# Reordering the TensorE and ScalarE programs in the last attention's pipeline

**Profiler page.** How to read it: one execution, slowest core, us unless ns; L and a number is a source line. 1 busy time by engine, 2 the same in 40 slices (tenths; PEclk the granted TensorE clock), 3 DMA queues, 4 the chain that set the end, 5 groups by cost and what they waited for, 6 DMA issues and landing times. The chain is left out here.

```text
span 1494.9 us, 43565 instructions
## 1 busy us (share of the span) xinstructions
PE 1287.4 (86%) x17135; PEld 1099.4 (74%) x17143; DVE 1013.0 (68%) x2619; ACT 890.3 (60%) x2064; POOL 568.8 (38%) x553
## 2 busy tenths in 40 slices
PE   7999999979999997997279985899946878887994
PEld 6888999967888895886135553799925766787994
DVE  8798898764434234997967778655469897663445
ACT  5666666643445454997646644566625667525884
POOL 3343333320000002332356650666266343453662
PEclk9999999999999999999589997999978899798997
DMA  6511100049994000440000001122122110012335
GB/s 205 190 35 29 38 23 3 3 75 150 159 173 42 1 2 20 137 127 5 0 22 20 21 3 57 52 74 71 54 65 54 34 41 31 31 34 69 96 88 187
DMA packets 148825, 94.13 MB, mean 63 GB/s; under 512 B 56240, under 2 KB 136624, under 8 KB 148112
## 3 DMA queue, kind: packets, MB, share of 16 engines
q1 hardware_dynamic: 139984, 73.51, 23.1%
q0 software_dynamic: 8640, 17.84, 4.0%
HBM read 51.32 MB, written 39.99 MB: 61 GB/s over the span
## 5 line engine op out<-in xcount | busy, mean ns | idle before, releaser
L1756 POOL DMA_INDIRECT moe_x_rows<-moe_rows,moe_source x71 | 85.6, 1206 | 84.7 <-DVE moe_source L1848 50.0
L439 POOL TENSOR_TENSOR wide_probs<-wide_probs,wide_key_mask 128x512 f32<-128x512 f32 x44 | 64.5, 1486 | 116.1 <-ACT wide_probs L623 116.1
L919 POOL TENSOR_TENSOR attn_col_bd<-attn_col_t,group_mask_sb 128x1024 f32<-128x1024 f32 x32 | 60.6, 1895 | 106.6 <-ACT attn_row_t L1150 106.6
L2464 DVE TENSOR_TENSOR moe_hidden<-banks,moe_gate 128x256 f32<-128x256 f32 x103 | 43.2, 423 | 83.7 <-ACT moe_gate L2661 82.1
L889 POOL MEMSET attn_v_bd<- 128x576 f32 x2 | 1.2, 615 | 250.9 <-POOLq L168 250.9
L2273 POOL DMA_INDIRECT moe_results<-moe_y_rows,moe_until_blocks x71 | 68.8, 969 | 50.3 <-issue 29.7
L2076 POOL DMA_INDIRECT moe_rows<-moe_xhat,moe_slot x64 | 62.2, 972 | 65.7 <-DVE moe_slot L2401 46.7
L3280 ACT ACTIVATE moe_router<-banks,moe_rb_sb 128x512 f32<-128x512 f32 x64 | 41.5, 689 | 63.1 <-PE banks L3413 45.4
L2226 POOL DMA_INDIRECT moe_until_blocks<-moe_results,moe_slot x64 | 60.8, 950 | 43.5 <-POOLq L168 25.5
L2885 PE MATMUL banks<-moe_xb_t,moe_until_blocks 128*128 128x128 f32 x568 | 75.0, 275 | 0.0
L2885 PEld LDWEIGHTS banks<-moe_xb_t,moe_until_blocks 128*128 128x128 f32 x568 | 69.0, 192 | 0.0
(11 more groups left out here) (464 smaller groups left out, 4319.2 us busy)
## 6 DMA issues: line engine op xcount, KB each, us to landing
moe_rows<-route_empty_sb SPq DMA_DIRECT2D x8, 2624.0 KB, 23.0
attn_ctx<-in_ctx_t SPq DMA_DIRECT2D x48, 128.0 KB, 2.1
moe_until_blocks<-moe_rows SPq DMA_DIRECT2D x71, 66.0 KB, 1.9
moe_pack_sb<-in_moe_pack SPq DMA_DIRECT2D x8, 578.0 KB, 3.9
moe_results<-moe_y_rows SPq DMA_DIRECT2D x71, 64.0 KB, 1.5
moe_w_sb<-in_moe_w SPq DMA_DIRECT2D x2, 2048.0 KB, 7.2
moe_until_back<-moe_results SPq DMA_DIRECT2D x16, 256.0 KB, 5.7
moe_pack_sb<-in_moe_pack SPq DMA_DIRECT2D x9, 384.0 KB, 4.5
```

The costliest lines, as they stand in the source:

```text
L439: nc.gpsimd.tensor_tensor(some, some, keys, ALU.mult).then_inc(masked, 1)
L919: nc.gpsimd.tensor_tensor(col_bd[:], col_t[u.parity][:].unsqueeze(1).to_broadcast(shape), w["group_mask"][:].unsqueeze(2).to_broadcast(sha ...
L1756: nc.gpsimd.indirect_dma_start(x_rows[b % GATHERS][:], None, rows, bass.IndirectOffsetOnAxis(ap=source[:, b:b + 1], axis=0)).then_inc(gath ...
L2464: nc.vector.tensor_tensor(hidden[m % DEEP][:].rearrange("p f t -> p (f t)"), hid_bank[m % DEEP][:, hid_cols:2 * hid_cols], gate[m % DEEP][ ...
```

**Timings so far.**

- time, median of 3 runs: 1500.97 us (1500.56 to 1504.05)
- the profiled execution's own time: 1496.69 us
- its span in the profile: 1494.9 us
- value products (`attend`) of the last attention, first and last start: 1122.1 to 1300.7 us
- stretch 1140 to 1290 us: TensorE matmuls busy: 121.61 us of 150
- the same stretch: VectorE busy: 129.81 us
- the same stretch: ScalarE busy: 98.42 us
- the same stretch: granted TensorE clock: 0.92 of full speed
- `heads_back` of steps 9, 10, 11, 12 start at: 1190.53, 1202.24, 1212.75, 1226.13 us

**Computes.**

```python
def _L3_xattn_ref(q, kv, q_w, q_b, k_w, k_b, v_w, v_b, o_w, o_b):
    h, c = (NUM_HEADS, HEAD_DIM)          # 16, 8
    qh = (q @ q_w.T + q_b).reshape(b, nq, h, c).transpose(0, 2, 1, 3)
    kh = (kv @ k_w.T + k_b).reshape(b, nkv, h, c).transpose(0, 2, 1, 3)
    vh = (kv @ v_w.T + v_b).reshape(b, nkv, h, c).transpose(0, 2, 1, 3)
    attn = jnp.einsum('bhqc,bhkc->bhqk', qh, kh) * SCALE
    attn = jax.nn.softmax(attn, axis=-1)
    out = jnp.einsum('bhqk,bhkc->bhqc', attn, vh)
    out = out.transpose(0, 2, 1, 3).reshape(b, nq, h * c)
    return out @ o_w.T + o_b
...
x = x + _L3_xattn_ref(_layernorm(x, axis=-1), ctx_1024, ...)
x = x + _L3_ffn_ref(_layernorm(x, axis=-1), ...)   # logits = x @ router_w.T + bias, top 2 of 8
```

**Modification.** No operation is added or removed. On ScalarE, `take_probs` of the second tile moves up behind that of the first, and `row` moves ahead of the copy of the values into `v_bd`. On TensorE, `probs_back` of the second tile moves ahead of `project`; `attend` of the second tile and `make_logits` move ahead of `values` and `scores`; `rows_back` moves ahead of `rank`.

```diff
--- before.py
+++ after.py
@@ -2679,6 +2679,7 @@
                                                  ACT.Exp, scale=scale).then_inc(pt_taken, 1)
                     if inside(c):
                         take_probs(0)
+                        take_probs(1)
                     if inside(p):
                         act.wait_ge(projected, p + 1)
                         if p >= 2:
@@ -2700,8 +2701,11 @@
                             ins = nc.scalar.activation(xhat[s % 2][:, t], core.x[:, at], ACT.Identity, bias=shift[:, at:at + 1],
                                                        scale=core.rstd[:, at:at + 1])
                         ins.then_inc(xhat_ready, 1)
-                    if inside(c):
-                        take_probs(1)
+                    if 0 <= s - 6 < 12:
+                        row(s - 6)
+                    if s == 18:
+                        row(12)
+                        row(13)
                     if inside(b):
                         act.wait_ge(v_made, b + 1)
                         if b >= 2:
@@ -2714,11 +2718,8 @@
                                                  p_bank[rows, 0:256].rearrange("p (n d) -> p n d", d=hd))
                         ins.then_inc(v_taken, 1)
                     if 0 <= s - 6 < 12:
-                        row(s - 6)
                         take_rows(s - 6, s - 6, 1)
                     if s == 18:
-                        row(12)
-                        row(13)
                         take_rows(12, 12, 2)
                     if s == STEPS_ALL - 2:
                         for m in range(4):
@@ -2914,27 +2915,27 @@
                         probs_back(c, 0)
                     if inside(f):
                         outputs(f)
+                    if inside(c):
+                        probs_back(c, 1)
                     if inside(p):
                         project(p)
                     if s == 1:
                         keep_warm(core, s_bank[3], 4)
                     if inside(c):
                         attend(c, 0)
-                        probs_back(c, 1)
+                        attend(c, 1)
+                    if 0 <= s - 7 < 12:
+                        make_logits(s - 7, s - 7, 1, h_bank)
                     if inside(b):
                         values(b)
                     if inside(p):
                         scores(p)
                     if s == 2:
                         keep_warm(core, core.bank[5], 4)
-                    if inside(c):
-                        attend(c, 1)
-                    if 0 <= s - 7 < 12:
-                        make_logits(s - 7, s - 7, 1, h_bank)
+                    if 0 <= s - 6 < 12:
+                        rows_back(s - 6, 0).then_inc(rt_made, 1)
                     if s >= 9 and s % 2 == 1 and s < 19:
                         rank((s - 9) // 2, False)
-                    if 0 <= s - 6 < 12:
-                        rows_back(s - 6, 0).then_inc(rt_made, 1)
                     if s == 18:
                         rows_back(12, 0)
                         rows_back(13, 256).then_inc(rt_made, 1)
```

**Effect.** Faster: a run takes 1.0% less time than it did.

| | before | after |
|---|---|---|
| time, median | 1501.68 us (4 runs, 1500.56 to 1504.05) | 1484.81 us (4 runs, 1482.67 to 1489.79) |
| span of the profiled execution | 1494.9 us | 1485.1 us |
| constant product of the last attention starts | 1087.73 us | 1097.11 us |
| from there to step 19's `heads_back` | 220.40 us | 202.25 us |
| from there to the last weighting (`lean`) | 163.90 us | 162.83 us |

The ratio of the times is 0.9895, 95% interval 0.9872 to 0.9917: 12 to 19 us less, 16.9 by the medians. In a second set beside other kernels the changed kernel took 1483.77 us, ratio 0.9893 (0.9856 to 0.9930). In the profiled execution of the changed kernel the last attention begins 9.4 us later, though the code ahead of it is the same; so the two have to be compared from its constant product on, and there the profile shows 19.2 us less (384.30 against 365.08).

What follows compares the result with a forecast made beforehand. VectorE, the fullest engine (129.81 of 150 us), was taken to bound odd steps and wait where even steps end. At most 9 to 10 us saved, less 2 to 3 charged, net about 6.5: 1494.5 us, range 1488.5 to 1502.

Steps and rivals of the forecast that it cites:

- step 18, put at nothing: Step 18 of the last attention: the prediction had no term for it and claimed no saving there.
- the 9.5 us that were counted: VectorE's five waits for logits, 12.1 us in all: about 2 us each can go, 9 to 10 at most.
- a charge that was not paid: Whole stage: 2 to 3 us lost to later masks and scores and, in even steps, the value copy behind the rows.
- the expert part, put at nothing: Behind the last attention: no term of its own; the net saving was to carry through to the end.
- The logits come about 2.6 us sooner in step 10: TensorE, step 10: logits at about 1209.1 instead of 1211.66, more than the 1.03 us that VectorE waited.

**Why the prediction was right in kind and too small.**

The kernel became 16.9 us faster by the medians (1501.68 to 1484.81 us, ratio 0.9895, interval 0.9872 to 0.9917); 6.5 us were forecast, with a range that ended at 1488.5 us. **The main cause is that two thirds of VectorE's idle time went.** VectorE is the fullest engine of the last attention; each of its steps opens with the router's logits, which TensorE used to make last. With both tiles' value products and the logits in one block, VectorE's idle time in steps 8 to 17 fell from 19.2 to 6.5 us, its busy time stayed, and those steps together became 12.8 us shorter (112.9 to 100.1). Where the clock was full in both profiles, steps 14 and 15, the pair went from 20.96 to 18.42 us and VectorE's idle time from 3.66 to 1.11 us.

The direction and the mechanism were right: the block brings the logits sooner and VectorE waits less. The sizes were not. From the constant product of the last attention on, the two profiles show 19.2 us less where 6.5 were forecast, and the missing 12.7 us are 5.4 (step 18, put at nothing), 3.3 (idle time of steps 8 to 17 beyond the 9.5 us that were counted), 2.5 (a charge that was not paid), 1.1 (the expert part, put at nothing) and rounding.

Point by point:

- *The logits come about 2.6 us sooner in step 10.* Right: 2.80 us, from 8.81 to 6.01 us after the step's first transpose. Putting the logits alone back behind the scores gave 5.5 us of the idle time and of the length of these steps back, and the kernel took 1489.12 us. The other 7.2 us of length went even with the logits last (112.9 to 105.7), with the second value products ahead of the values and scores.
- *Five waits for the logits add up to 12.1 us; 9 to 10 us of that can go.* For these waits that was about right: they fell by 10.3 us, from 12.1 to 1.8. It failed as the whole of VectorE's idle time. Length less busy time gives 19.2 us in steps 8 to 17, and 12.8 went; the waits for ranks and for the output product, which the forecast didn't count, fell from 3.6 to 1.0 us.
- *2 to 3 us are charged for later scores and the value copy held behind the rows.* This term failed: nothing of it was paid in the combination. With the second tile's turn and exponentials moved up alone the kernel took 1507.11 us, 4 us more. But with both tiles' value products behind the projection, ScalarE's 2.4 us of masks and rows (1.93 + 0.48 us in step 10) are covered by 2.66 us of TensorE work (2.05 + 0.61 us), and scores start only 0.45 us later within step 10 (7.17 instead of 6.72 us after its first transpose). Moving the rows alone changed the time by -0.1% (-0.3% to 0.0%), and leaving them out of the change left its gain (1486.56 us).
- *Nothing was counted for step 18.* This is the largest term that was mis-sized. The step lay behind the stretch that was read (1140 to 1290 us), and its VectorE wait of 5.75 us with it. It fell from 15.93 to 10.57 us. The order is worth 1.5 us of that: at a mean clock of 0.87 the old order took 12.02 us, while the new one took 10.5 at 0.86. The other 4 us go with the granted clock: 0.57 and 0.55 in two profiles of the kernel before, 0.74 or more in every kernel that was changed in any way. Timed, the new order in step 18 alone brought 6 us (3 to 9), and the new order everywhere but there 14 us (9 to 19); what the step is worth of the timed gain is known no better than that.

Summed: 12.8 + 5.4 us in the stage, and 1.1 us in the expert part behind it, is the 19.2 us of the two profiles; the timed runs say 12 to 19. The 1.1 us is not clear of chance, as that part took 162.7 to 164.2 us over all fourteen profiles.

The gain belongs to the combination. The second tile's turn and exponentials moved up alone cost 4 us; its value products and the logits moved up alone cost 12 us (TensorE stood 18.4 us before exponentials that ScalarE did too late, and the clock was lower as well, 0.82 against 0.91); both together brought 16. While TensorE stood there, it took up nothing that is written further down: in step 12 of that kernel it waited 1.56 us, made the second value products at 1249.11 us and began the values only at 1250.71. The Trainium skill has the same rule (TensorE: Matmul & The Clock Gate, Step-by-step: what each phase is for): matmuls stay in program order, and only weight loads are pulled ahead.

Is it the clock and not the order? Not in steps 8 to 17. The kernel with the rows alone moved keeps the old order of the value products and logits; here it stands over the changed kernel in its second profile, ten steps each, at the same mean clock and the same VectorE time:

```profile
1185.40:1297.50 112.10, 92.40 (x1448) 78.35 (x1448) 93.79 (x332) 73.13 (x170) 46.93 (x54) 0.91 0.11 33
1183.66:1283.79 100.13, 88.67 (x1448) 76.92 (x1448) 93.79 (x332) 73.35 (x170) 46.87 (x54) 0.91 0.12 37
```

Five profiles with the old order there and a mean clock between 0.82 and 0.98 in steps 10 and 11 took 112.1 to 114.5 us for these ten steps; four of the new order (0.90 to 0.97) took 100.1 to 100.2. Even the shortest of each pair of steps over those five profiles add up to 109.9 us, so by this count at least 9.8 of the 12.8 us are the order. The clock moved single pairs by 2 us, but mostly from one to another. It has two levels, and the trace shows both: eight transposes of a tile took 1.04 us in step 10 at a granted clock of 1.00 and 1.92 us in step 12 at 0.50. The Trainium skill names them in the same page (What's actually happening), 1.2 and 2.4 GHz.

What stays open is why the lower level settles on step 18 of the kernel before in both of its profiles, and with it how much of the timed 16.9 us is the clock: by the profiles about 4 in step 18, and at most 3 in the steps before. A single profile doesn't settle it, as the rows moved alone took as much off step 18 (12.06 us) with hardly a change of the time. It also stays open why moving the logits alone in the old order made the kernel 10 us faster (1492.58 us), more than half of the whole gain: in its profile 3.9 us of it lie in step 18, about 2 us in the ten steps before are the order at like clock, and most of the rest lies in pairs with a higher clock. The whole change is faster by a further 6 to 8 us, and in the kernel with the logits alone moved VectorE waited 9.1 us for the second value products instead.

**What to carry to other kernels.**

Take an engine's idle time from length less busy time, stage by stage to the very end of the stage, and not from one line of the list of waits: other lines of it may shrink with the change too, and the stretch that is read cuts others off. In an engine's in-order program, put what the fullest engine opens its next step with first among what is ready, and fill another engine's known delay (here 2.4 us of masks) with work of the same length; the pieces of such a move have to be judged together, since each alone may cost time where the whole brings a gain. And when one profile shows a large gain in one short step, compare the granted clock of that step, and profile the kernel before a second time, ahead of giving it to the change.

**What the runs showed of the hardware that was not expected.**

The granted clock went with the program and not only with the execution. Two profiles of the kernel before had 0.57 and 0.55 in step 18, though TensorE was busy 15.36 of its 15.93 us; two of the changed kernel had 0.85 and 0.86. In the one profile of the kernel with only the rows moved, an edit to the order of short operations, the low stretch was gone from step 18 (0.87) and from the pair 12-13 (0.92 instead of 0.82) and stood in the pair 10-11 (0.86 instead of 0.97), with 0.1% of the time to show for it. The timed runs of the kernel before lay between 1490.3 and 1510.3 us in one set of 24, so a difference of 0.3% shows only in the median of many.
